# Token rows for the attention values by DMA from a token-wise copy of the input instead of by transposes

**Profiler page.** One profiled execution on the slowest core, in us unless ns is written; L12 is line 12 of the kernel. 1 busy time (PEld: TensorE's weight loads), 2 busy tenths in 40 slices (PEclk: granted clock), 3 DMA queues, 4 the chain that ended last, 5 costly groups with the idle time before them and its releaser, 6 DMA issues. The chain is left out here.

```text
span 1592.5 us, 28072 instructions
## 1 busy us (share of the span) xinstructions
PE 1250.9 (79%) x9604; PEld 1091.9 (69%) x9605; DVE 876.6 (55%) x2584; ACT 649.9 (41%) x1299; POOL 682.9 (43%) x674
## 2 busy tenths in 40 slices
PE   3479789879869969969978978790299788898880
PEld 3377678678659759749758767660299787887880
DVE  4505864864765664873774586554155455555461
ACT  0442544444355165155254254310155454554440
POOL 5010107207306404603601710715377777777773
PEclk9679979969969969978987987985599999999995
DMA  4996103103203112112211300622477899999986
GB/s 169 424 379 277 60 10 131 74 3 128 83 4 113 42 62 88 65 62 71 82 60 41 114 1 14 181 66 74 171 229 226 325 323 340 360 358 369 350 311 239
DMA packets 67264, 257.86 MB, mean 162 GB/s; under 512 B 15296, under 2 KB 19744, under 8 KB 61728
## 3 DMA queue, kind: packets, MB, share of 16 engines
q1 hardware_dynamic: 28464, 114.04, 21.1%
q0 software_dynamic: 31776, 123.45, 20.0%
q10 hardware_dynamic: 6912, 18.88, 3.0%
HBM read 113.51 MB, written 142.66 MB: 161 GB/s over the span
## 5 line engine op out<-in xcount | busy, mean ns | idle before, releaser
L359 POOL DMA_INDIRECT slots_dram<-x2t,slot x288 | 285.1, 990 | 550.1 <-DVE slot L875 464.7
L1131 POOL DMA_INDIRECT y_dram<-ybuf,y_to x320 | 320.4, 1001 | 118.9 <-issue 62.8
L1167 PE MATMUL bank<-three_at,hT 128*128 x640 | 170.0, 389 | 41.4 <-DVE ybuf L1264 41.3
L1264 DVE SCALAR_TENSOR_TENSOR ybuf<-bank,weight,pages_in 128x256 f32<-128x256 f32 x320 | 144.2, 480 | 73.9 <-PE bank L1167 73.9
L594 PE MATMUL bank<-PT,XT 96*128 96x96 f32 x1536 | 183.4, 274 | 0.1
L594 PEld LDWEIGHTS bank<-PT,XT 96*128 96x128 f32 x1536 | 177.8, 192 | 0.8 <-issue 0.3
L1157 PEld LDWEIGHTS bank<-xT,key 128*128 128x128 f32 x1280 | 170.7, 194 | 8.6 <-ACT xT L1196 0.2
L1157 PE MATMUL bank<-xT,key 128*128 128x128 f32 x1280 | 171.4, 278 | 0.0
L1167 PEld LDWEIGHTS bank<-three_at,hT 128*128 128x128 f32 x640 | 109.5, 193 | 58.0 <-issue 48.1
L701 ACT COPY XT<-bank 96x512 f32<-96x512 f32 x192 | 104.3, 589 | 91.0 <-PE bank L582 90.8
L433 PE MATMUL bank<-Z,wvT 128*128 128x384 f32 x384 | 134.7, 500 | 8.4 <-DVE X L785 6.9
(11 more groups left out here) (176 smaller groups left out, 2108.3 us busy)
## 6 DMA issues: line engine op xcount, KB each, us to landing
slots_dram<-x2t POOLq DMA_DIRECT2D x18, 2340.0 KB, 29.8
pages_in<-slots_dram SPq DMA_DIRECT2D x80, 520.0 KB, 5.5
y_in<-y_dram SPq DMA_DIRECT2D x48, 768.0 KB, 7.2
out_dram<-o_out ACTq DMA_DIRECT2D x48, 384.0 KB, 7.7
three_at<-in_x SPq DMA_DIRECT2D x4, 2304.0 KB, 9.0
X<-in_x SPq DMA_DIRECT2D x4, 2304.0 KB, 8.4
R<-rsum_row SPq DMA_DIRECT2D x8, 1152.0 KB, 6.8
y_dram<-ybuf,y_to POOLq DMA_INDIRECT x320, 5.1
```

The source lines that it names most:

```text
L359: nc.gpsimd.indirect_dma_start(out=slots_d, out_offset=bass.IndirectOffsetOnAxis(ap=slot[:, t, k:k + 1], axis=0), in_=x2t[:, t, :], in_off ...
L1131: nc.gpsimd.indirect_dma_start(out=y_d, out_offset=bass.IndirectOffsetOnAxis(ap=y_to[:, u % UN:u % UN + 1], axis=0), in_=ybuf[:, u % UN, : ...
L1167: nc.tensor.matmul(bank[4 + (2 * k + h) % 4][:, 0:C], hT[:, k % XP, h, :], vals_sb[:, bass.ds(es[h], 1), :], start=True, stop=True).then_i ...
L1264: stt(ybuf[:, u % UN, :], bank[4 + u % 4][:, 0:C], weight[:, r, u % PG:u % PG + 1], pages_in[:, r, u % PG, 0:C], ALU.mult, ALU.add).then_i ...
```

**Starting point.**

- median time: 1590.64 us (1589.55 to 1592.96)
- profiled execution: 1594.26 us, its span 1592.5 us
- PE busy, weight loads: 1250.9 us (79%), 1091.9 us (69%)
- DVE, ACT, POOL busy: 876.6, 649.9, 682.9 us
- load of R (1152 KB), issue to landing: 6.8 us, 8 times
- load of an image (2304 KB), issue to landing: 8.4 to 9.0 us

**Computes.**

```python
# B, C, H, W = 8, 256, 48, 48
xn = (x - mean_c(x)) / sqrt(var_c(x) + 1e-6)
q, k, v = Wq xn + bq, Wk xn + bk, Wv xn + bv        # 32, 32, 256 channels
energy_H = einsum('bchw,bcjw->bhwj', q, k)          # the token's column
energy_W = einsum('bchw,bchj->bhwj', q, k)          # the token's row
att = softmax(concatenate([energy_H, energy_W], -1))
out = einsum('bcjw,bhwj->bchw', v, att[..., :48]) + einsum('bchj,bhwj->bchw', v, att[..., 48:])
x = x + gamma * out
t = to_tokens(x)                                     # B, 2304, 256
sel = sigmoid(layernorm(t) @ expert_sel.T); val, idx = top_k(sel, 2)
x = from_tokens(t + sum over the two experts of val * relu(layernorm(t) @ keys[e]) @ values[e])
```

**Patch.** The program gets a second input, the same image data laid out token by token. XT becomes six buffers, one for each chunk. SyncE loads all six for the columns at the beginning of an image, and each again for the rows once direction 0 has used it. The reciprocal deviations go through DRAM to reach tokens on the partitions (RL). VectorE scales the six column chunks in place, after it has formed the negated maxima; ScalarE scales the six row chunks, the first three between the stores of Z with a lag of three chunks. The transposes, the copies to XT and the reordered copy xc are gone; the sums move from bank 6 to bank 5, and TensorE waits for the ranks to be used ahead of direction 1 instead of ahead of the sums. The mean isn't subtracted in the token rows, as it isn't in xn (the weights are centred).

```diff
+    rows_d = x_tok.rearrange("b (n l a) w c -> b n (a w) l c", l=PAIRS, a=2)
+    cols_d = x_tok.rearrange("b h (n l a) c -> b n l a h c", l=PAIRS, a=2)
+    rstd_d = nc.dram_tensor("rstd_row", (NT,), F32, kind="Internal").ap()
-        XT = sb("XT", [L, 2, PAIRS, C])
+        last_two = sb("last_two", [L, 2, PAIRS, C])
+        first_four = three_at[0:L, 2 * XN:2 * XN + 4 * PAIRS * C].rearrange("p (n l c) -> p n l c", n=4, c=C)
+        XT = [first_four[:, n] for n in range(4)] + [last_two[:, n] for n in range(2)]
+        RL = sb("RL", [L, 2, H // 2])
@@ SyncE
+            def load_tokens(i, o, n):
+                if o == 1:
+                    d = rows_d[bass.ds(i, 1), n].rearrange("o p l c -> (o p) l c")
+                    sp.dma_start(XT[n], d).then_inc(xt_loaded[n], 16)
+                else:
+                    for a in range(2):
+                        d = cols_d[bass.ds(i, 1), n, :, a].rearrange("o l h c -> (o h) l c")
+                        sp.dma_start(XT[n][a * H:(a + 1) * H], d).then_inc(xt_loaded[n], 16)
+
             def front(i, p, both):
+                if both:
+                    sp.wait_ge(z_part[1], i * NJ)
+                for n in range(NCH):
+                    load_tokens(i, 0, n)
+                sp.wait_ge(rstd_ready, i + 1)
+                sp.dma_start(rstd_d.rearrange("(t p) -> p t", p=P), sv[0][:, 3, :], allow_slow_non_contiguous=True).then_inc(rstd_out, 16)
+                sp.wait_ge(rstd_out, i * 16 + 16)
+                sp.dma_start(RL[:, 1], rstd_d.rearrange("(r p) -> p r", p=L), allow_slow_non_contiguous=True).then_inc(rstd_in, 16)
+                by_w = rstd_d.rearrange("(h r a) -> a h r", h=H, a=2)
+                for a in range(2):
+                    sp.dma_start(RL[a * H:(a + 1) * H, 0], by_w[a], allow_slow_non_contiguous=True).then_inc(rstd_in, 16)
...
+                sp.wait_ge(z_part[0], i * NJ + CH)
+                load_tokens(i, 1, 0)
                 sp.wait_ge(rsum_ready, i + 1)
...
                 sp.dma_start(R[:], rsum_d.broadcast_to([P, NT])).then_inc(rsum_in, 16)
+                for n in range(1, NCH):
+                    sp.wait_ge(z_part[0], i * NJ + CH * n + CH)
+                    load_tokens(i, 1, n)
@@ TensorE
-                def turn(o, n):
-                    for h in range(2):
...
-                                last = nc.tensor.transpose(bank[4 + k % 2][0:L, (l * CH + c) * P:(l * CH + c + 1) * P],
-                                                           (xc, xn)[o][:, c, t:t + L], ident[:])
-                        last.then_inc(xt_turned[o], 1)
                 def attend(o, n):
-                    pe.wait_ge(xt_ready[o], i * NJ + 2 * n + 2)
+                    pe.wait_ge(xt_ready[o], i * NCH + n + 1)
...
-                pe.wait_ge(xc_ready, i + 1)
-                turn(0, 0)
                 if both:
                     rank(i - 1)
-                turn(0, 1)
-                if both:
-                    pe.wait_ge(rank_used, i)
...
                 for o in range(2):
                     if o == 1:
                         pe.wait_ge(z_col, i * NJ + NJ)
-                        turn(1, 0)
+                        if both:
+                            pe.wait_ge(rank_used, i)
                     for n in range(NCH):
-                        if n + 1 < NCH and (o, n) != (0, 0):
-                            turn(o, n + 1)
                         attend(o, n)
@@ ScalarE
-                for c in range(CH):
-                    last = nc.scalar.copy(xc[:, c, :].rearrange("p (w h) -> p w h", w=W),
-                                          xn[:, c, :].rearrange("p (h w) -> p w h", h=H))
-                last.then_inc(xc_ready, 1)
-                def keep(o, n):
...
+                def scale_rows(n):
+                    if n == 0:
+                        act.wait_ge(rstd_in, i * 48 + 48)
+                    act.wait_ge(xt_loaded[n], i * 48 + 48)
+                    for l in range(PAIRS):
+                        last = nc.scalar.activation(XT[n][:, l], XT[n][:, l], ACT.Copy, scale=RL[:, 1, n * PAIRS + l:n * PAIRS + l + 1])
+                    last.then_inc(xt_ready[1], 1)
...
+                for n in range(NCH):
+                    store_z(n)
+                    if n >= LAG:                      # LAG = 3
+                        scale_rows(n - LAG)
+                for n in range(NCH - LAG, NCH):
+                    scale_rows(n)
@@ VectorE, between nm_ready and choose_top
+                dve.wait_ge(rstd_in, i * 48 + 48)
+                for n in range(NCH):
+                    dve.wait_ge(xt_loaded[n], i * 48 + 32)
+                    tt(XT[n], XT[n], RL[:, 0, n * PAIRS:(n + 1) * PAIRS].rearrange("p (l o) -> p l o", o=1).broadcast_to([L, PAIRS, C]),
+                       ALU.mult).then_inc(xt_ready[0], 1)
```

More of the change, by code:

```diff
@@ L17, with build @@
 PAGE = P
-def build(nc, x, Wq, bq, Wk, bk, Wv, bv, gamma, expert_sel, keys, values, out):
+def build(nc, x, x_tok, Wq, bq, Wk, bk, Wv, bv, gamma, expert_sel, keys, values, out):
     B, C, H, W = x.shape
@@ L78, in build @@
         owner_all = ctx.enter_context(nc.sbuf_tensor("owner_all", [P, NPAGE], F32))
-        X0, xn, xc = (three_at[:, k * XN:(k + 1) * XN].rearrange("p (c t) -> p c t", c=CH) for k in range(3))
+        X0, xn = (three_at[:, k * XN:(k + 1) * XN].rearrange("p (c t) -> p c t", c=CH) for k in range(2))
         X = [X0, sb("X1", [P, CH, NT])[:]]
@@ L172, in build @@
         normed = sem("normed")
-        xc_ready = sem("xc_ready")
         qk_done = sem("qk_done")
@@ L194, in build @@
         rsum_in = sem("rsum_in")
-        xt_turned = [sem(f"xt_turned{o}") for o in range(2)]
+        xt_loaded = [sem(f"xt_loaded{n}") for n in range(NCH)]
+        rstd_out = sem("rstd_out")
+        rstd_in = sem("rstd_in")
         xt_ready = [sem(f"xt_ready{o}") for o in range(2)]
@@ L244, in build @@
         THIRD = TPB // 3
+        LAG = 3
         SENT = 16 * THIRD * TOPK
@@ L278, in _ @@
                 sp.wait_ge(aug_placed, 32 * k + 32)
-            def front(i, p, both):
+            def load_tokens(i, o, n):
[6 more added lines that the diff above has]
+                        sp.dma_start(XT[n][a * H:(a + 1) * H], d).then_inc(xt_loaded[n], 16)
+            def front(i, p, both):
+                if both:
+                    sp.wait_ge(z_part[1], i * NJ)
+                    sp.sem_inc(sp_passed, 1)
+                for n in range(NCH):
+                    load_tokens(i, 0, n)
+                sp.wait_ge(rstd_ready, i + 1)
+                sp.sem_inc(sp_passed, 1)
+                sp.dma_start(rstd_d.rearrange("(t p) -> p t", p=P), sv[0][:, 3, :], allow_slow_non_contiguous=True).then_inc(rstd_out, 16)
+                sp.wait_ge(rstd_out, i * 16 + 16)
+                sp.sem_inc(sp_passed, 1)
+                sp.dma_start(RL[:, 1], rstd_d.rearrange("(r p) -> p r", p=L), allow_slow_non_contiguous=True).then_inc(rstd_in, 16)
+                by_w = rstd_d.rearrange("(h r a) -> a h r", h=H, a=2)
+                for a in range(2):
+                    sp.dma_start(RL[a * H:(a + 1) * H, 0], by_w[a], allow_slow_non_contiguous=True).then_inc(rstd_in, 16)
                 if not (isinstance(i, int) and i == B - 1):
@@ L376, in front @@
                 pool.wait_ge(var_ready, i + 1)
+                if both:
+                    pool.wait_ge(rstd_out, i * 16)
                 nc.gpsimd.tensor_tensor(sv[0][:, 3, :], sv[0][:, 2, :], mhalf[:], ALU.pow).then_inc(rstd_ready, 1)
@@ L593, in attend @@
                         for l in range(PAIRS):
-                            last = nc.tensor.matmul(bank[k % 4][:, l * L:(l + 1) * L], XT[:, n % 2, l, c * P:(c + 1) * P],
+                            last = nc.tensor.matmul(bank[k % 4][:, l * L:(l + 1) * L], XT[n][:, l, c * P:(c + 1) * P],
                                                     PT[o][:, n * PAIRS + l, :], start=True, stop=True)
                         last.then_inc(z_part[o], 1)
-                pe.wait_ge(xc_ready, i + 1)
-                turn(0, 0)
                 if both:
                     rank(i - 1)
-                turn(0, 1)
-                if both:
-                    pe.wait_ge(rank_used, i)
                 for o in range(2):
@@ L608, in front @@
                     for l in range(H):
-                        last = nc.tensor.matmul(bank[6][0:H, (1 + o) * P:(1 + o) * P + W], pick[:, H - 1 - l:2 * H - 1 - l],
+                        last = nc.tensor.matmul(bank[5][0:H, (1 + o) * P:(1 + o) * P + W], pick[:, H - 1 - l:2 * H - 1 - l],
                                                 PT[o][:, l // 2, (l % 2) * W:(l % 2 + 1) * W], start=(l == 0), stop=(l == H - 1))
@@ L622, in front @@
                             pe.wait_ge(sums_kept, i + 1)
-                            nc.tensor.transpose(bank[6][:, 0:P], SC[:], ident[:]).then_inc(sums_turned, 1)
+                            nc.tensor.transpose(bank[5][:, 0:P], SC[:], ident[:]).then_inc(sums_turned, 1)
             def back(i, p):
@@ L709, in store_z @@
```

(11 more changed lines are left out.)

**Effect.** Change in run time: +7.7%.

The changed kernel takes 1714.1 us (median of three, 1712.78 to 1718.05) against 1590.64 us: the ratio is 1.0768, with a 95% interval of 1.0742 to 1.0793. It is slower by 123 us, and the forecast of 1612 us, with a range up to 1655 us, missed it.

The account below looks back on a forecast made before the run. TensorE was taken to bound the attention part, idling only where a DRAM round trip or an eviction holds it. First image 15 us plus 8 × 1 us made 23 us slower: 1612 us, range 1565 to 1655 us.

Parts of the forecast that it names:

- The saving on TensorE: Attention, per image: without the transposes all twelve chunks give back about 10 us, the two turns before the sums about 2.
- Where the saving before the row direction goes: Second direction: chunk 1 lands near 498, start stays near 501, earlier saving becomes waiting; only 4 to 5 us gain remains.
- The price of the clock: Second direction, after the gap: the clock may drop to half for three chunks, costing 5 to 6 us.
- The size of gap that matters: Ahead of the second direction: a gap of 7 us may drop TensorE's clock.
- The first image: First image: DMA engines are full from 120 to 140, late 1 KB rows must share them, 15 us more.
- The sum: Whole kernel: 15 us for the first image plus 8 × 1 us, 23 us slower; chance of slower 0.62.
- the other side: Every image: loads land by 496 and the clock holds, 5 us shorter each, time 1558 us; chance of faster 0.32.

**Why the prediction was wrong.**

The main cause of the measured outcome: where transposes on TensorE had fed the row direction almost without a break, TensorE now waits for token rows that are loaded late and scaled by ScalarE, a gap of 8 to 10 us in every image after the first, and after it its clock stands at half for the whole row direction. In one run, with the gap filled by transposes whose results nothing uses, images in which the clock held took 124.4 and 125.6 us, and images in which it fell took 134.5 to 137.3 us; the kernel before takes 125.9 us. The other part is the first image, 54 us longer: its row loads had to share full DMA engines with the prefill of the expert pages, and the prefill itself started 26 us later.

Point by point:

- **The saving on TensorE.** The prediction put about 10 us on the removed transposes inside the two directions and about 2 us on the two turns before the sums. The first was right: at full clock six chunks take 11.0 us (5.5 for three, 3.7 for the last two, 2.0 for the first) where they took 14.3 to 14.5 us, and the 3.2 us in which the row direction's first two transposes stood ahead of it need no longer be spent on them. Before the sums it was not: VectorE's six scalings (1.21 us each) came ahead of the choice of experts, TensorE waited 1.7 us for that choice (hits) and ran the matmuls that rank the tokens at half clock, and the column direction began only 0.4 us earlier in the mean of seven images.
- **Where the saving before the row direction goes.** The prediction said that the first row chunk behind the load of R, the reciprocal sums, in SyncE's queue lands near 498 (on the clock of a middle image of the kernel before) and that the row direction starts near 501, as before, so that the saving turns into waiting. The mechanism was right: with all row loads put ahead of R, ScalarE's wait for them vanished and a middle image fell from 136.5 to 129.7 us, as short as with no row loads at all (129.4 us). The size was off: the row load took 10.7 us from issue to landing (median of three), so the chunk was there at 500.3, counted from the same event of the image; the start came at 503.4, 2.7 us later than before in that image (2.3 us in the mean), and the gap was 10.1 us and not 7.
- **The price of the clock.** This is the step that failed for the middle images. The prediction took half clock for three chunks, 5 to 6 us, from what the kernel before showed after TensorE's wait for the maxima to come back through DRAM (half clock for some 12 us), and set it against a gain of 4 to 5 us. In fact the clock stayed at 0.50 for all six chunks and into the projection behind them, for some 25 us after the gap: 20.8 us in place of 11.0, a price of 9.8 us, against a gain in the row direction of 3.3 us. An image's 10.6 us are 2.3 us of later start, 6.5 us of longer row direction (20.8 against 14.3 with four of its six transposes in), and 1.8 us, the rest, behind it. The Trainium skill, in "TensorE: Matmul & The Clock Gate", section on HAM oscillation, describes a wait on DMA that recurs ahead of each short stretch of matmuls and throws the clock back each time. The trace agrees: behind the wait of 8 to 10 us the clock is at 0.50 in all seven images after the first.
- **The size of gap that matters.** The prediction tied the fall of the clock to a gap of 7 us. A 3.2 us gap did it as well, in every middle image, both with the row loads left out and with the loads put first: 20.6 and 20.3 us for the row direction. Cutting the gap to a third returned the late start and hardly anything of the clock: with the loads put first the row direction starts about 4 us earlier than in the kernel before, and the image is still 3.8 us longer. With 36 idle transposes in that gap as well, the clock held in all seven images until a later stall, on R, and a middle image took 127.0 us.
- **The first image.** 15 us were forecast for rows that share full DMA engines; it lost 54 us. This is the second step that failed. The sharing was right as a mechanism and mis-sized: with the row loads left out the first image falls by 35.9 us (188.9 to 153.0), and with the prefill's second half held back the waits for row chunks fall from 53.6 to 6.5 us. The order in SyncE's queue had a part here too: with the row loads put ahead of R, and so ahead of the prefill's second half, the first image falls by 18.1 us. The Trainium skill, in "DMA: Bandwidth & Descriptors", section on queues, rings and completion order, says that each DMA engine goes round its queues packet by packet. The trace fits that: from 108 to 180 us the prefill's queue moved 23.9 MB in 1446 packets and SyncE's 3.55 MB in 2608, and a 384 KB row load in 1 KB pieces took a median of 37 us (the first four) and 56 us (the last two), against 10 to 12 us over all images.
- **What the prediction left out.** The other 18 us of the first image (153.0 less the 135.2 of before) are left without any row load. There the prefill starts at 61.9 instead of 35.0 us and has landed at about 177 instead of 146 us. The second image's load, which the prefill waits for, goes out 25 us later, as it stands in SyncE's queue behind the column loads and behind the write of the reciprocal deviations, 2304 elements of 4 bytes, which takes 16 us of them; ScalarE then waits 49.4 us for the prefill. No run moved that write or that load alone, so this part is read from the traces and not tested.
- **The sum.** It was 15 + 8 x 1 = 23 us. Measured: -4.2 at the start, +53.7 in the first image, 6 x 10.6, and +10.4 for the last attention to the end, together 123.5 us between the two spans. The direction was right; the range stopped 59 us short, as both the first image and the price of the clock had been put at a fraction of their size. Two small slips changed nothing: 1590.6 and 23 make 1614 us and not 1612, and the other side's 5 us in each of eight images make 1551 us and not 1558.

**What to carry to other kernels.**

TensorE work that does nothing but move data may be what holds its clock: before it is taken out, look at what will stand in its place at the end of the stretch, and price the clock over the whole stretch behind the gap: here a gap of 3.2 us was followed by half clock for the 20 us of the row direction. A load that reuses a buffer in mid-phase is worth trying first in its queue (6.8 us an image here), and whatever is then behind it should be asked for its own reader: with the row loads ahead of R and the gap filled, the stall moved to R. Look at the first iteration apart from the steady one, since it shares the DMA engines with the set-up.

**What the runs showed of the hardware that was not expected.**

- The clock came back at different times after a gap: in the kernel before about 12 us after the 7.2 us wait for the maxima (half clock into the stretch 470 to 474 us, full from 474); in the changed kernel about 25 us after the 10 us gap, with TensorE busy almost all the time (half clock until 601, 0.78 from 601 to 603 us). Why they differ stays open.
- Behind filler at full clock, gaps of 1.60, 1.45 and 0.36 us were survived and gaps of 1.42, 1.75, 1.84 and 2.08 us of the same run were not; a gap of 3.2 us, with the row loads left out or put first, was never survived. What decides stays open.
- Transposes of the identity ran at a granted clock of 1.00 through 8.5 us of filler, and 4.1 us of them in place of the 3.2 us gap kept it at 1.00 in seven images of seven.
- A write of 2304 single fp32 elements from 128 partitions to DRAM took 14.3 to 16.2 us from issue to the next instruction that waits for it, in the first image and in the later ones (31.76 to 47.99, 352.50 to 366.79), while the three reads back landed in 2.6 to 4.8 us.
